# Cross-attention with routed experts: projection and attention joined in one stage, blank rows scattered later

### What does this kernel compute?

```python
def _L0_xattn_ref(q, k, v, Wq, Wk, Wv, Wfc, bfc):
    qh = (q @ Wq.T).reshape(N, S_, HEADS, HEAD_DIM).transpose(0, 2, 1, 3)
    kh = (k @ Wk.T).reshape(N, S_, GROUPS, HEAD_DIM).transpose(0, 2, 1, 3)
    vh = (v @ Wv.T).reshape(N, S_, GROUPS, HEAD_DIM).transpose(0, 2, 1, 3)
    kh, vh = jnp.repeat(kh, GROUP_HEADS, axis=1), jnp.repeat(vh, GROUP_HEADS, axis=1)
    attn = jax.nn.softmax(jnp.einsum('bhqd,bhkd->bhqk', qh, kh) / math.sqrt(HEAD_DIM), axis=-1)
    out = jnp.einsum('bhqk,bhkd->bhqd', attn, vh).transpose(0, 2, 1, 3).reshape(N, S_, EMBED)
    return out @ Wfc.T + bfc
...
x = x + _L0_xattn_ref(_layernorm(x), ctx_2048, ctx_2048, ...)
h = _layernorm(x)
topk_w, topk_idx = lax.top_k(softmax(h @ gate_w.T), 2)      # weights made to sum to 1
moe = sum over e of cw[:, e] * (silu(g) * u @ w2[e]),  g, u = split(h @ w1[e])
x = x + moe + (silu(h @ sw1.T) * (h @ sw2.T)) @ sw3.T
```

### What was edited?

The projection stage is gone as a stage. The first three chunks (`LEAD`) are projected ahead of the attention loop in the attention's own block; the other five are projected inside it, a quarter of a chunk in each tile's slot, three chunks ahead of the tile: slot 0 of four transposes, 1 and 2 form the queries, 3 the keys and values. All of a projected chunk's products in the loop go one after another through one PSUM bank, `project_ps`; `out_ps`, `back_ps` and `max_ps` share `misc_ps` for that. Some work changes engine: the normalisation of x goes from DVE to ACT (`centre`), the third part of the queries and keys and the split of the row maxima from DVE to POOL. The blank rows are no longer written over all of `sorted_x` during the attention; routing computes on DVE the rows that stay blank, and 7 indirect scatters behind the 64 of the tokens write them.

```diff
+LEAD, V_CHUNKS, SCRATCH_TILE = 3, 4, 16
...
+        def chunk_of(k):
+            c = k // CHUNK_TILES + LEAD
+            return (c if c < CHUNKS else None), k % CHUNK_TILES
...
+        project_ps = psum("project_ps", [P, 512], F32)
+        out_ps = misc_ps[:, 0:EMBED]
+        max_ps = misc_ps[:].bitcast(BF16)[0:SEQ, 2 * EMBED:2 * EMBED + P]
+        def xt_ps(c, h):
+            return score_ps[h] if c < LEAD else project_ps
...
         @block.sync
+                if k >= 1:
+                    to_load, quarter = (k - 1) // CHUNK_TILES + BUFFERS - 1, (k - 1) % CHUNK_TILES
+                    if to_load < CHUNKS:
+                        per_slot = HEAD_DIM // CHUNK_TILES
+                        load_operands(to_load, range(quarter * per_slot, (quarter + 1) * per_slot))
+                c, j = chunk_of(k)
+                if c is not None:
+                    if j == 0 and c > LEAD:
+                        store_keys(c - 1)
+                    if j == 1 and c + 1 < CHUNKS:
+                        load_context(c + 1)
+                    if j == 2 and c + 3 < CHUNKS:
+                        load_x(c + 3)
+                    if j == 3:
+                        store_queries(c)
...
         @block.gpsimd
             for k in range(TILES + 5):
+                c, j = chunk_of(k)
                 if 5 <= k:
                     normalise(k - 5)
+                if c is not None:
+                    if j == 0 and c > LEAD:
+                        small_keys(c - 1)
+                    if j == 1 and c > LEAD:
+                        add_bias(c)
+                    if j == 2:
+                        small_queries(c, 0)
+                    if j == 3:
+                        small_queries(c, 1)
+                        if c + 2 < CHUNKS:
+                            deviation(c + 2)
+                if k < TILES:
+                    split_maxima(k)
...
         @block.tensor
+            for c in range(LEAD):
+                transpose_x(c, 0)
+                transpose_x(c, 1)
+                if c >= 1:
+                    transpose_v(c - 1)
+                queries(c, 0)
+                queries(c, 1)
+                keys_values(c)
+            transpose_v(LEAD - 1)
...
             for k in range(TILES + 4):
+                if a_on:
+                    scores(k, (0, 1))
                 if m_on:
                     transpose_max(k - 1)
-                if a_on:
-                    scores(k, (0, 1))
+                if c is not None:
+                    if j == 0:
+                        transpose_x(c, 0)
+                    elif j < 3:
+                        queries(c, j - 1)
+                    else:
+                        keys_values(c)
                 if c_on:
                     values(k - 3, 1)
...
                 if a_on:
                     scores(k, (3,))
+                if c is not None:
+                    if j == 0:
+                        transpose_x(c, 1)
+                    if j == 3:
+                        transpose_v(c)
...
         @block.vector
                 if a_on:
                     maxima(k, (0, 1))
+                if c is not None:
+                    if j in (1, 2):
+                        rest_of_queries(c, j - 1)
+                    if j == 3:
+                        rest_of_keys(c)
...
                     maxima(k, (3,))
-                    split_maxima(k)
...
+                if c is not None:
+                    if j == 3:
+                        keep_values(c)
+                    if c + 2 < CHUNKS:
+                        take_stats(c + 2, j)
+                        take_means(c + 2, j)
...
                         for half in sorted_in:
                             sp.wait_ge(half, 16 * TOP_K * SORT_TILES)
+                        sp.wait_ge(keep.blank_in, 16 * BLANK_TILES)
...
+            pool.wait_ge(keep.blank_rows_set, 1)
+            for g in range(BLANK_TILES):
+                nc.gpsimd.indirect_dma_start(
+                    io.sorted_x, bass.IndirectOffsetOnAxis(ap=keep.blank_row[:, g:g + 1], axis=0),
+                    keep.blank[:, g, :], None).then_inc(keep.blank_in, 16)
```

More of the change, by code:

```diff
@@ L76 @@
 SHARED_FIRST = 24
[L77 to L102, removed]
@@ new lines, in kv_ps, with v_ps, k_part, by_batch @@
+        def kv_ps(c):
+            return pv_ps if c < LEAD else project_ps
+        def v_ps(c):
+            ps = nat_ps if c < LEAD else project_ps
+            return ps[:, 0:CHUNK_TILES * KV].rearrange("p (i d) -> p i d", i=CHUNK_TILES)
+        def k_part(t):
+            halves = k_parts[:, t].rearrange("p (a r) -> p a r", a=2)[:, :, 0:CHUNK]
+            return halves.rearrange("p a (i n) -> p a i n", i=CHUNK_TILES)[:, :, :, 0:SEQ]
+        def by_batch(flat):
+            return flat.rearrange("p (a i q) -> p a i q", a=2, i=CHUNK_TILES)
@@ new lines, in by_slot, with buffer @@
+        def by_slot(flat):
+            return flat.rearrange("p (n q) -> p n q", q=SEQ)
+        def buffer(p):
+            return (p // CHUNK_TILES) % BUFFERS, p % CHUNK_TILES
+        def chunk_of(k):
+            c = k // CHUNK_TILES + LEAD
+            return (c if c < CHUNKS else None), k % CHUNK_TILES
+        q_weights_in, kv_weights_in, bias_in, out_weights_in = (
+            sem("q_weights_in"), sem("kv_weights_in"), sem("bias_in"), sem("out_weights_in"))
+        x_in, ctx_in = [sem(f"x_in{c}") for c in range(CHUNKS)], [sem(f"ctx_in{b}") for b in range(2)]
@@ new lines, in attention_phase @@
+        k1_ready, k_rest_ready, k2_ready, k3_ready = (
+            sem("k1_ready"), sem("k_rest_ready"), sem("k2_ready"), sem("k3_ready"))
+        v_t_ready, v_ready, k_zeroed, bias_added = sem("v_t_ready"), sem("v_ready"), sem("k_zeroed"), sem("bias_added")
+        v_zeroed, blocks_set, half_set = sem("v_zeroed"), sem("blocks_set"), sem("half_set")
+        q_stored, k_stored = [sem(f"q_stored{b}") for b in range(2)], sem("k_stored")
+        qkv_in = [sem(f"qkv_in{b}") for b in range(BUFFERS)]
@@ L467, in attention_phase @@
+        rest_in = [sem(f"rest_in{b}") for b in range(BUFFERS)]
         identb_ready, v_placed = sem("identb_ready"), sem("v_placed")
@@ L488, in _, with load_x, load_context, store_queries @@
         def _(sp):
+            def load_x(c):
+                sp.dma_start(x_sb[:, c * CHUNK_TILES:(c + 1) * CHUNK_TILES, :],
+                             io.x[c * CHUNK:(c + 1) * CHUNK, :].rearrange("(i p) f -> p i f", p=P)
+                             ).then_inc(x_in[c], 16)
+            def load_context(c):
+                if c >= 2:
+                    sp.wait_ge(kv_done, c - 1)
+                sp.dma_start(ctx_t[:, c % 2], io.ctx_t[c * P:(c + 1) * P]).then_inc(ctx_in[c % 2], 16)
+            def store_queries(c):
+                sp.wait_ge(q3_ready, HALVES * (c + 1))
+                for t in range(3):
+                    sp.dma_start(io.q_dram[t, c:c + 1].rearrange("c a p n -> p (c a) n"),
+                                 q_parts[:, c % 2, t].rearrange("p (a i) h q -> p a (i h q)", a=2)
+                                 ).then_inc(q_stored[c % 2], 16)
@@ new lines, in store_keys, with load_operands @@
+            def store_keys(c):
+                sp.wait_ge(k3_ready, c + 1)
+                for t in range(3):
+                    sp.dma_start(io.k_dram[t, c:c + 1].rearrange("c a p n -> p (c a) n"),
+                                 k_parts[:, t, 0:2 * CHUNK].rearrange("p (a n) -> p a n", a=2)
+                                 ).then_inc(k_stored, 16)
+            def load_operands(c, pieces):
+                b = c % BUFFERS
+                if pieces.start == 0:
+                    sp.wait_ge(q_stored[c % 2], STORED * (c // 2 + 1))
+                    sp.wait_ge(k_stored, STORED * (c + 1))
+                    if c >= BUFFERS:
+                        sp.wait_ge(shifted_done, UNITS * CHUNK_TILES * (c - BUFFERS + 1))
+                for n in pieces:
+                    if n >= MAX_ROW:
+                        if c < BUFFERS:
+                            sp.dma_start(k_op[b][n::HEAD_DIM].rearrange("p g i n -> p (g i n)"), io.k_rest
+                                         ).then_inc(rest_in[b], 16)
+                            unused = q_op[b][n::HEAD_DIM]
+                        else:
+                            unused = q_op[b][n::SEQ]
+                        sp.dma_start(unused.rearrange("p h i n -> p (h i n)"), io.q_rest[0:unused.shape[0]]
+                                     ).then_inc(qkv_in[b], 16)
+                        continue
+                    for op, of, part in ((k_op[b], io.k_dram, K_PART[n]), (q_op[b], io.q_dram, Q_PART[n])):
+                        sp.dma_start(op[n::HEAD_DIM].rearrange("p h i n -> p (h i n)"),
+                                     of[part, c:c + 1].rearrange("c a (d h) n -> (c a d) (h n)", d=HEAD_DIM)
+                                     ).then_inc(qkv_in[b], 16)
@@ L495, in place_maxima @@
```

(267 more changed lines are left out.)

479 lines of the change are left out of this document (122 added, 357 removed).

### Where does the old version spend its time?

How to read it: one execution, slowest core, us unless ns; L and a number is a source line. 1 busy time by engine, 2 the same in 40 slices (tenths; PEclk the granted TensorE clock), 3 DMA queues, 4 the chain that set the end, 5 groups by cost and what they waited for, 6 DMA issues and landing times. The chain is left out here.

```text
span 695.9 us, 12199 instructions
## 1 busy us (share of the span) xinstructions
PE 538.7 (77%) x3190; PEld 351.7 (51%) x3191; DVE 380.0 (55%) x1047; ACT 255.7 (37%) x633; POOL 242.0 (35%) x286
## 2 busy tenths in 40 slices
PE   2885445599898899986920899669999999999960
PEld 2432222355565556653400577447767767677640
DVE  4856264588887888851075244314444444444488
ACT  1443124165565556662510333213333333333310
POOL 4542040023333333343004777713333333333410
PEclk9977677599999999997975799969999999999985
DMA  6589995417655753114401444313233233332298
GB/s 215 187 220 268 264 248 167 124 59 177 151 144 148 174 148 97 51 64 186 94 0 61 164 154 159 109 58 108 94 102 106 91 106 98 98 106 91 73 392 298
DMA packets 61013, 98.38 MB, mean 141 GB/s; under 512 B 12321, under 2 KB 51361, under 8 KB 59009
## 3 DMA queue, kind: packets, MB, share of 16 engines
q1 hardware_dynamic: 52317, 71.76, 37.0%
q0 software_dynamic: 8656, 26.13, 10.2%
HBM read 53.48 MB, written 40.70 MB: 135 GB/s over the span
## 5 line engine op out<-in xcount | busy, mean ns | idle before, releaser
L1220 PE MATMUL f_up_ps<-w_up,f_x_t 128*128 (+1 forms) x412 | 144.2, 473 | 0.5 <-ACT f_x_t L1251 0.5
L1159 POOL DMA_INDIRECT token_y<-f_y,f_y_rows x71 | 68.1, 959 | 132.7 <-DVE f_y L1294 129.6
L705 DVE TENSOR_REDUCE row_max<-score_ps 128x8 f32<-128x512 f32 x128 | 85.0, 686 | 12.7 <-PE score_ps L552 9.5
L1275 DVE TENSOR_TENSOR f_act<-f_up_ps,f_gated 128x176 f32<-128x176 f32 x103 | 35.2, 342 | 103.7 <-ACT f_gated L1258 103.7
L656 ACT ACTIVATE probs<-shift_ps 128x512 f32<-128x512 f32 x128 | 73.0, 596 | 44.9 <-PE shift_ps L570 44.8
L1220 PEld LDWEIGHTS f_up_ps<-w_up,f_x_t 128*128 128x128 f32 x412 | 71.3, 193 | 25.4 <-issue 1.2
L1239 PE MATMUL f_y_ps<-w_down,f_act_t 88*128 (+1 forms) x206 | 64.5, 395 | 5.8 <-issue 5.5
L1258 ACT ACTIVATE f_gated<-f_up_ps 128x176 f32<-128x176 f32 x103 | 32.7, 317 | 98.6 <-PE f_up_ps L1220 98.6
L1183 PE MATMUL f_xt_ps<-ident,f_x_in 128*128 128x128 f32 x190 | 37.4, 280 | 32.7 <-DMA f_x_in<-xn_all 21.7
L1240 PE MATMUL f_y_ps<-w_down,f_act_t 88*128 (+1 forms) x206 | 62.1, 383 | 0.0
L1140 POOL DMA_INDIRECT sorted_x<-xn_all,row x56 | 53.8, 961 | 19.6 <-issue 16.1
(11 more groups left out here) (129 smaller groups left out, 870.0 us busy)
## 6 DMA issues: line engine op xcount, KB each, us to landing
q_op<-q_dram SPq DMA_DIRECT2D x48, 256.0 KB
f_x_in<-sorted_x SPq DMA_DIRECT2D x71, 128.5 KB, 2.1
sorted_x<-blank SPq DMA_DIRECT2D x34, 257.0 KB
f_chosen<-token_y POOLq DMA_DIRECT2D x8, 1024.0 KB, 14.3
q_dram<-q_parts SPq DMA_DIRECT2D x24, 256.0 KB, 4.8
k_op<-k_dram SPq DMA_DIRECT2D x48, 128.0 KB
x_sb<-in_x SPq DMA_DIRECT2D x8, 512.0 KB, 5.1
xn_all<-in_ctx_t SPq DMA_DIRECT2D x8, 512.0 KB, 7.9
```

The lines of the kernel that those rows point to most:

```text
L705: nc.vector.reduce_max(row_max[:, p % 2, 8 * u:8 * u + 8], score_ps[u % 2][:].rearrange("p (n t) -> p n t", t=SEQ), AX.X).then_inc(max_rea ...
L1159: nc.gpsimd.indirect_dma_start(io.token_y, bass.IndirectOffsetOnAxis(ap=y_rows[k % WAYS][:], axis=0), y_sb[k % WAYS][:], None).then_inc(y_ ...
L1220: last = nc.tensor.matmul(up_ps[b][:], x_t[b][:, h], w_up[:, h, e, :], start=(h == 0), stop=(h == HALVES - 1))
```

### What were the times without the change?

| what | us |
|---|---|
| time, median of three runs | 700.55 |
| the profiled execution's own time | 697.79 |
| its span in the profile | 695.9 |
| PE (TensorE) busy | 538.7 |
| DVE (VectorE) busy | 380.0 |
| ACT (ScalarE) busy | 255.7 |
| POOL (GpSimd) busy | 242.0 |

### Did it help?

Run time went down by 0.54%.

The changed kernel takes 696.2 us (median of 15 runs, 694.09 to 696.99) against 699.34 us for the kernel before (15 runs): a ratio of 0.9946, with a 95% interval of 0.9933 to 0.996. It is faster by half a per cent, which is clear of the noise: the means of the 15 runs lie 3.8 us apart, the medians 3.1 us.

A forecast was written before the change was run, and what follows sets the result against it. The prediction held that the stages follow one another, so time saved up to the attention's end counts in full: 700.55 - 28 for joining + 9 for the scatters = 681 us, range 662 to 700 us.

The forecast's parts named there:

- Joining the two stages: Projection and attention: the attention ends at 293 us in place of 321.3, a gain of 28 us.
- The seven scatters: Before the first sorted tile: its load waits for the last scatter on POOL, 7 x 1.26 = 9 us more.
- The place of the bound: Up to the attention's end: stages follow one another, so what is saved there, 28 us, counts in full.
- The start: Before the attention loop: loads, three chunks at some 12 us each, store and reload put first scores near 55 us.
- The joint slot: Attention loop: 20 slots with a quarter chunk's projection each, 7.0 us of PE work, taken as 7.6 us a slot.
- strongest way to slower: Joint slots: stages wait on each other through one PSUM bank and DMA queue, 9.2 us a slot, 713 us; slower 0.11.
- The DVE work that finds the blank rows: Routing: it runs on DVE beside POOL's scatters and should cost nothing.

### Why was the prediction wrong?

The main cause, stated outright: the order in which the changed kernel's programs issue their work held PE back, for about 10 us through the transfer queue and another 10 us through POOL. With x and the context issued early, and nothing else changed, the kernel took 685.5 us; with POOL's operations for a later chunk put behind the split that the next slot wants, and nothing else changed, also 685.5; as changed it took 696.2. Joining the two stages was itself worth what it had been reckoned at: with both of these edits and the seven scatters replaced by copies the attention ended at 293.0 us, 28 us earlier than before, and the kernel took 670.2 us against 699.1 before. The seven scatters put about 9 us on the chain, as forecast. What the change has left, a ratio of 0.9946 or about 4 us, is the small rest of large terms.

- **The place of the bound.** It was said that what is saved up to the attention's end counts in full. That held: in the profiled executions the attention ended 10.1 us earlier, the part behind it became 8.4 us longer, and the span is 1.7 us shorter. Over all runs the median moved by 3.1 us.
- **The start.** The first scores were put near 55 us and came at 58.9. With x of three chunks and the context of the third issued early they came at 55.1: the estimate was right for the work, and the order of the loads cost 3.8 us here. In the changed kernel x of chunk 4 and the context of chunk 2 are issued behind the first operand loads, and DVE waits 14.9 us for x of chunk 4.
- **The joint slot: the step that failed.** A joint slot is the time in which one tile's attention and a quarter of a chunk's projection share the engines. The prediction took 7.6 us for each of 20, "with PE about as full as in the attention before, and some waits through the one PSUM bank". PE transposes a tile's row maxima once in each slot; between the first of these and the one of slot 20, 19 slots took 228.55 - 64.16 = 164.4 us, 8.65 each and 20 us over the 144.4 predicted. One slot holds over half of that: from 64.16 to 83.06 us, 18.9 us, while DVE waits 16.2 us for x of chunk 5 and PE 13.8 us behind it. Three chunk edges, the fourth slot of a chunk and the one after it, hold the other half: with POOL's split of the maxima ahead of its deviation alone these six slots shrink by 3.0, 3.5 and 3.6 us an edge. Outside these places the size was right: a chunk of four slots then takes 30.6 us, 7.65 a slot. In an undisturbed slot of 7.75 us PE works 6.87, where 7.0 had been reckoned. With all three edits the attention ended at 293.0 us, which is what the prediction had summed to, but in part by luck: one of the first slots still took 13.6 us, with PE waiting 5.1 us for row maxima queued behind operand loads, and copies of the blanks made three later slots 2.9 us longer, while the other stretches came out shorter than summed.
- **The wait named was the wrong one.** The prediction did name chaining in order as its strongest way to slower, but gave it 9.2 us a slot all along, through PSUM bank and DMA queue. No row shows PE waiting for `project_ps`, the bank of the projection. A small wait stands at the other shared bank, `misc_ps`: 0.87 us before most transpositions of the maxima, for ACT's copy `heads_t`, 9.9 us over the joint slots; no run took it away, so what it costs is not shown. The queue held PE up only at the start; and POOL's order, which stood in the diff to be read (`deviation` above `split_maxima`), was not priced at all.
- **The scatters.** Seven times 1.26 us, 9 us, on the chain to the first sorted tile: right. Without them, with the blanks copied during the attention, PE waited 10.7 us for that tile and not 20.6, and the kernel took 690.4 us. PE had waited 11.0 us already in the kernel before, so nothing could hide them. The DVE work that finds the blank rows cost nothing that shows: with it and without the scatters it is 134.9 us from the attention's end to the load of the first sorted tile, against 134.5 before.

On the order of work, the Trainium skill, "Perfetto Trace Analysis", section "Tensor Engine Instruction (MATMUL, LD_WEIGHTS)", says that ACT, DVE and GpSimd take their instructions strictly first in, first out. This trace agrees: DVE had the last maximum of a tile ready at 129.8 us, and POOL split it at 133.04, behind four operations for a later chunk, the first of which started only after 5.27 us of idle time.

### What carries over to other kernels?

When two stages are joined, each engine's program becomes one queue for both, and an operation that can wait may stand ahead of one that can't. Before timing, go through each queue, the one that issues transfers too, and ask of every operation what it waits for and who wants the one behind it: a load whose place is free from the start belongs where the transfers idle, and work for a later chunk belongs behind work for the next slot. And a price on the far side of a stage is charged in full where an engine already waits there: here seven scatters of 1.26 us, in front of a tile for which PE had already waited 11.0 us.

### What did the runs show of the hardware?

A short wait of PE cost more than its length. At the edge of the first chunk that is projected in the loop, PE waited 2.28 us for POOL's split of the row maxima. The wait ended at 99.50 us and followed matmuls at full clock; the granted clock of the next stretch was lower, as the busy time by stretch of the changed kernel shows (span, PE, PEld, DVE, ACT, POOL, clock, DMA share, GB/s):

```profile
93.00:97.00 4.00, 3.42 (x40) 2.31 (x38) 3.26 (x9) 3.46 (x7) 0.00 (x0) 1.00 0.69 170
...
99.50:103.30 3.80, 3.80 (x17) 2.08 (x18) 0.00 (x0) 1.46 (x3) 1.06 (x1) 0.57 0.34 116
103.30:107.95 4.65, 3.78 (x43) 2.90 (x42) 4.25 (x11) 3.53 (x7) 1.44 (x5) 0.99 0.74 174
```

For 3.8 us PE runs at 0.57, so mostly at 1.2 GHz, and then at 2.4 again. The slot took 8.45 us; with the split put ahead of POOL's work for a later chunk the same slot ran at 1.00 throughout and took 6.85:

```profile
98.24:105.09 6.85, 5.97 (x59) 4.29 (x60) 5.03 (x13) 4.99 (x10) 3.34 (x8) 1.00 0.67 189
```

That is 1.6 us less, as much as 3.8 us of work at 0.57 in place of 1.00 lose (3.8 x 0.43). The slot before it, which holds the wait, fell by 1.4 us, from 9.51 to 8.10, since 0.87 of PE's 2.28 us stayed as a wait for ACT. So a chunk edge cost 3.0 to 3.6 us where PE's wait was 2.3 to 2.8. The Trainium skill, "TensorE: Matmul & The Clock Gate", section "HAM oscillation — how this bites in real kernels", says that waits between bursts of matmuls bring TensorE back to its slow clock, so that the next burst starts slow. Its example has longer waits; these rows show the same fall after 2.28 us, and the measurement decides.

The second thing was the price of a crowded queue. In the kernel that copies the blanks during the attention, copies of 514 KB from device memory to device memory, one in each of the last 12 slots, made three of these slots longer by 2.4 us in all. PE waited 1.9 us there for the small transfers of the row maxima, which go through the same queue; without the copies it has no such wait in these slots. The transfers' mean share was 0.76 over these three slots (238 to 262 us) and 0.58 over all twelve (228 to 291 us); the other nine kept their 5.35 us.
